# Second attention's 64x64 inverse: one group of eight head pairs, half of the products written to the other 64 partitions

### What is the reference?

```python
def iterative_inv(K, n_iter=6):
    denom = jnp.max(jnp.sum(K, axis=-2), axis=-1)[..., None, None]
    V = jnp.swapaxes(K, -1, -2) / denom
    for _ in range(n_iter):
        KV = K @ V
        V = 0.25 * V @ (13.0 * I - KV @ (15.0 * I - KV @ (7.0 * I - KV)))
    return V
...
kernel1 = softmax(q @ k_lm.T); kernel2 = softmax(q_lm @ k_lm.T); kernel3 = softmax(q_lm @ k.T)
SV = kernel1 @ iterative_inv(kernel2) @ (kernel3 @ v)
out = SV @ w_proj
```

### What was edited?

The two groups become one of all eight pairs. The products of pairs 0 to 3 stay on their partitions; those of pairs 4 to 7 land on the other 64, and pairs `s` and `s+4` are issued in turn, so that four consecutive matmuls address the four 64x64 tiles of the array. Each ScalarE copy of a square and each final VectorE addition is cut into three instructions (pairs 0 to 3 on 128 partitions, and pairs 4 to 7 twice on 64, read from one half and written to the other). VectorE's `uq` reads the copied square in SBUF in place of PSUM. `Q`, `uq` and `tm` each become one instruction for all eight pairs. The first step's factor 0.25 moves to other scales. `kT` becomes four 128x128 transposes, and `A` writes two banks of the ring, the second under the name `A+`. All order lists are written anew, those of the first attention too.

```diff
-        GROUPS = [(0, 4), (4, 8)]
+        GROUPS = [(0, NS)]
...
-        bank = [ctx.enter_context(nc.psum_tensor(f"b_bank{i}", [P, 512], fp32)) for i in range(8)]
-        I = bank[6:8]
+        bank = [ctx.enter_context(nc.psum_tensor(f"b_bank{i}", [P, 512], fp32)) for i in range(6)]
+        products = ctx.enter_context(nc.psum_tensor("b_inverse", [P, NS, P], fp32))
...
+        LOW, HIGH = slice(0, 64), slice(64, 128)
+        parts = [(slice(0, P), slice(0, 4), slice(0, P)), (LOW, slice(4, NS), HIGH), (HIGH, slice(4, NS), LOW)]
+        def lands(s, e):
+            return HIGH if (e == 1) == (s < 4) else LOW
...
 (VectorE, A)
-                    ring.emptied(V.tensor_tensor(
-                        out=aw[:, par, :, 0:M], in0=gb[:].rearrange("p (s m) -> p s m", m=M),
-                        in1=dinv[:, par].unsqueeze(2).broadcast_to([P, NS, M]), op=ALU.mult), n, item)
+                    for i, name in enumerate((item, "A+")):
+                        s = slice(i, NS, 2)
+                        ring.emptied(V.tensor_tensor(
+                            out=aw[:, par, s, 0:M], in0=ring.filled_bank(dve, n, name)[:, 0:4 * M].rearrange("p (s m) -> p s m", m=M),
+                            in1=dinv[:, par, s].unsqueeze(2).broadcast_to([P, 4, M]), op=ALU.mult), n, name)
 (VectorE, R)
-                    square = I[gr][:, 0:(b - a) * AW].rearrange("p (s m) -> p s m", m=AW)[:, :, k]
-                    V.scalar_tensor_tensor(out=uq[:, a:b, k], in0=aw[:, par, a:b, k], scalar=7.0,
-                                           in1=square, op0=ALU.mult, op1=ALU.subtract).then_inc(s_uq, 1)
+                    V.scalar_tensor_tensor(out=uq[:, a:b, k], in0=aw[:, par, a:b, k], scalar=7.0 * unit(i),
+                                           in1=sq[:, a:b, k], op0=ALU.mult, op1=ALU.subtract).then_inc(s_uq, 1)
 (VectorE, N)
-                    V.scalar_tensor_tensor(out=aw[:, par, a:b, k], in0=tm[:, a:b, k], scalar=15.0,
-                                           in1=prod[:, :, k], op0=ALU.mult, op1=ALU.add).then_inc(s_aw, 1)
+                    for half, heads, there in parts:
+                        V.scalar_tensor_tensor(out=aw[half, par, heads, k], in0=tm[half, heads, k], scalar=15.0,
+                                               in1=products[there, heads, k], op0=ALU.mult,
+                                               op1=ALU.add).then_inc(s_aw, 1)
 (ScalarE, R)
-                    A(sq[:, a:b, :], square, ACT.Copy, scale=0.25).then_inc(s_sqc, 1)
+                    for half, heads, there in parts:
+                        A(sq[half, heads, :], products[there, heads, 0:AW], ACT.Copy,
+                          scale=unit(i) ** 2).then_inc(s_sqc, 1)
 (TensorE, kT)
-                    for s in range(NS):
-                        for e in range(2):
-                            r = slice(64 * e, 64 * e + 64)
-                            last = mm(gb[r, s * M:(s + 1) * M], k2n[r, par, s, :], ident[r, r], start=True, stop=True)
+                    for s in range(4):
+                        last = nc.tensor.transpose(gb[:, s * P:(s + 1) * P], k2n[:, par, 2 * s:2 * s + 2, :], ident[:])
 (TensorE, R; N is changed alike)
-                    for s in range(a, b):
+                    for s in (0, 4, 1, 5, 2, 6, 3, 7):
                         for e in range(2):
                             r = slice(64 * e, 64 * e + 64)
-                            last = mm(I[gr][r, (s - a) * AW:(s - a + 1) * AW], aw[r, par, s, 0:M], aw[r, par, s, :],
+                            last = mm(products[lands(s, e), s, 0:AW], aw[r, par, s, 0:M], aw[r, par, s, :],
                                       start=True, stop=True)
```

More of the change, by code:

```diff
@@ L584, in claimed @@
                 yield n, f"bi{q}"
+        if x == "A":
+            yield n, "A+"
         kind = "score" if x[:5] == "score" else x[:2]
@@ L1214, in body @@
                     k = slice(0, AW) if i < ITERS - 1 else slice(M, AW)
-                    pool.wait_ge(s_sqc, step(n, i, gr))
+                    pool.wait_ge(s_sqc, len(parts) * step(n, i, gr))
                     nc.gpsimd.tensor_tensor(out=tm[:, a:b, k], in0=aw3[:, a:b, k], in1=sq[:, a:b, k],
@@ L1417, in body @@
                     if i == 0:
-                        ring.brought_out(act, n, ["A"] + [f"w{s}" for s in range(NS)])
+                        ring.brought_out(act, n, ["A", "A+"] + [f"w{s}" for s in range(NS)])
                     k = slice(0, AW) if i < ITERS - 1 else slice(M, AW)
                     if i > 0:
-                        act.wait_ge(s_aw, step(n, i - 1, gr))
+                        act.wait_ge(s_aw, len(parts) * step(n, i - 1, gr))
                     elif n > 0:
                         act.wait_ge(s_tm, step(n - 1, ITERS - 1, gr))
-                    A(aw3[:, a:b, k], aw[:, par, a:b, k], ACT.Copy, scale=3.25 / 15).then_inc(s_aw3, 1)
+                    A(aw3[:, a:b, k], aw[:, par, a:b, k], ACT.Copy, scale=13 * unit(i) / 15).then_inc(s_aw3, 1)
                 elif item[0] == "R":
@@ L1484, in body @@
                     pe.wait_ge(s_k2, (n + 1) * 7)
-                    pe.nop(nofuse=True)
-                    for s in range(NS):
-                        for e in range(2):
-                            r = slice(64 * e, 64 * e + 64)
-                            last = mm(gb[r, s * M:(s + 1) * M], k2n[r, par, s, :], ident[r, r], start=True, stop=True)
+                    for s in range(4):
+                        last = nc.tensor.transpose(gb[:, s * P:(s + 1) * P], k2n[:, par, 2 * s:2 * s + 2, :], ident[:])
                 elif item == "A":
+                    both = [gb, ring.claim(pe, n, "A+")]
                     ring.brought_out(pe, n, ["kT"], item)
                     pe.nop(nofuse=True)
-                    for s in range(NS):
+                    for s in range(4):
                         for e in range(2):
-                            r = slice(64 * e, 64 * e + 64)
-                            last = mm(gb[r, s * M:(s + 1) * M], k2T[r, s, :], k2T[r, s, :], start=True, stop=True)
+                            for i in range(2):
+                                r = slice(64 * i, 64 * i + 64)
+                                last = mm(both[i][64 * e:64 * e + 64, s * M:(s + 1) * M], k2T[r, 2 * s + e, :],
+                                          k2T[r, 2 * s + e, :], start=True, stop=True)
+                                if s == 3 and e == 1:
+                                    ring.filled(last, n, ("A", "A+")[i])
+                    return
                 elif item[:2] == "sc":
@@ L1544, in body @@
                     if i == 0 and gr == 0:
-                        ring.brought_out(pe, n, ["A"] + [f"w{s}" for s in range(NS)])
+                        ring.brought_out(pe, n, ["A", "A+"] + [f"w{s}" for s in range(NS)])
                     if i > 0:
-                        pe.wait_ge(s_aw, step(n, i - 1, gr))
+                        pe.wait_ge(s_aw, len(parts) * step(n, i - 1, gr))
                     elif n > 0:
-                        pe.wait_ge(s_aw, step(n - 1, ITERS - 1, gr))
+                        pe.wait_ge(s_aw, len(parts) * step(n - 1, ITERS - 1, gr))
                     a, b = GROUPS[gr]
                     pe.nop(nofuse=True)
-                    for s in range(a, b):
+                    for s in (0, 4, 1, 5, 2, 6, 3, 7):
                         for e in range(2):
                             r = slice(64 * e, 64 * e + 64)
-                            last = mm(I[gr][r, (s - a) * AW:(s - a + 1) * AW], aw[r, par, s, 0:M], aw[r, par, s, :],
+                            last = mm(products[lands(s, e), s, 0:AW], aw[r, par, s, 0:M], aw[r, par, s, :],
                                       start=True, stop=True)
@@ L1563, in body @@
                     pe.nop(nofuse=True)
-                    for s in range(a, b):
-                        c = slice((s - a) * AW + k.start, (s - a) * AW + k.stop)
+                    for s in (0, 4, 1, 5, 2, 6, 3, 7):
                         for e in range(2):
                             r = slice(64 * e, 64 * e + 64)
-                            last = mm(I[gr][r, c], sq[r, s, 0:M], uq[r, s, k], start=True, stop=True)
+                            last = mm(products[lands(s, e), s, k], sq[r, s, 0:M], uq[r, s, k], start=True, stop=True)
                     last.then_inc(s_pd, 1)
                 elif item == "Z":
-                    pe.wait_ge(s_aw, step(n, ITERS - 1, len(GROUPS) - 1))
+                    pe.wait_ge(s_aw, len(parts) * step(n, ITERS - 1, len(GROUPS) - 1))
                     pe.nop(nofuse=True)
@@ L1651 @@
[L1651 to L1660, removed]
@@ new lines @@
+        2.yT3 4.k1 3.weigh4 3.weigh5 3.weigh6 3.weigh7 4.wT 2.pj3 4.q1 3.turn8 3.turn9 3.turn10 3.yT0 3.score12 4.xb
+        4.v0 4.xbT 3.turn11 3.pj0 4.ckv 4.v1 3.turn12 3.turn13 3.turn14 3.weigh8 3.weigh9 3.weigh10 3.weigh11
+        4.score0 3.yT1 3.turn15 3.weigh12 3.weigh13 3.weigh14 3.weigh15 3.pj1 3.yT2 5.xT0 5.xT1 3.pj2 3.yT3 5.lc
```

(108 more changed lines are left out.)

430 lines of the change are left out of this document (155 added, 275 removed).

### Where does the old version spend its time?

One profiled execution on the slowest core, in us unless ns is written; L12 is line 12 of the kernel. 1 busy time (PEld: TensorE's weight loads), 2 busy tenths in 40 slices (PEclk: granted clock), 3 DMA queues, 4 the chain that ended last, 5 costly groups with the idle time before them and its releaser, 6 DMA issues. The chain is left out here.

```text
span 1145.2 us, 37794 instructions
## 1 busy us (share of the span) xinstructions
PE 988.4 (86%) x15437; PEld 721.7 (63%) x15437; DVE 775.2 (68%) x1967; ACT 619.5 (54%) x1387; POOL 480.6 (42%) x491
## 2 busy tenths in 40 slices
PE   6789889886998979887988998588799999886888
PEld 3466676663776666656676776456577677564653
DVE  4788898875655996766466566757665667666246
ACT  2456756681664664555665665347465576373530
POOL 1435345335535450066423346700754256526421
PEclk9799999998998989999999999779799999987999
DMA  9700000002221000012110101200122010201543
GB/s 314 247 2 3 3 2 3 3 3 102 85 80 58 25 21 14 3 38 73 44 54 12 38 26 31 60 1 2 57 75 70 25 44 12 74 12 47 162 130 102
DMA packets 51081, 61.76 MB, mean 54 GB/s; under 512 B 5600, under 2 KB 46176, under 8 KB 50912
## 3 DMA queue, kind: packets, MB, share of 16 engines
q1 hardware_dynamic: 43584, 42.51, 11.5%
q0 software_dynamic: 5760, 15.74, 4.3%
q10 hardware_dynamic: 1568, 1.09, 0.3%
HBM read 29.70 MB, written 29.62 MB: 52 GB/s over the span
## 5 line engine op out<-in xcount | busy, mean ns | idle before, releaser
L728 POOL TENSOR_TENSOR a_pr<-a_pr,a_smax 128x512 f32<-128x512 f32 x128 | 133.2, 1040 | 221.2 <-DVE a_smax L841 213.2
L1216 POOL TENSOR_TENSOR b_tm<-b_aw,b_sq 128x320 f32<-128x320 f32 (+1 forms) x96 | 74.3, 777 | 223.1 <-ACT b_sq L1431 217.9
L927 ACT ACTIVATE a_pr<-a_pr 128x512 f32<-128x512 f32 x128 | 78.7, 631 | 55.0 <-POOL a_pr L728 54.8
L835 DVE TENSOR_TENSOR a_pr<-a_bank,a_mask 128x512 f32<-128x512 f32 x128 | 83.2, 682 | 35.7 <-PE a_bank L1030 35.1
L1568 PE MATMUL b_bank<-b_uq,b_sq 64*64 64x80 f32 (+1 forms) x1536 | 75.4, 237 | 20.5 <-DVE b_uq L1323 17.8
L1555 PE MATMUL b_bank<-b_aw 64*64 64x80 f32 x1536 | 75.9, 242 | 19.9 <-DVE b_aw L1332 19.4
L933 ACT ACTIVATE a_pT<-a_bank 128x512 f32<-128x512 f32 x128 | 70.5, 599 | 34.9 <-PE a_bank L1039 28.3
L1205 POOL TENSOR_TENSOR b_pa<-b_pa,b_asum 128x512 f32<-128x512 f32 x64 | 67.1, 1049 | 50.6 <-DVE b_asum L1315 47.2
L1555 PEld LDWEIGHTS b_bank<-b_aw 64*64 64x64 f32 x1536 | 63.7, 140 | 38.9 <-issue 38.1
L1196 POOL TENSOR_TENSOR b_pa<-b_pa,b_amax 128x512 f32<-128x512 f32 x64 | 67.0, 1047 | 49.2 <-ACT b_pa L1403 42.3
L1568 PEld LDWEIGHTS b_bank<-b_uq,b_sq 64*64 64x64 f32 x1536 | 63.1, 140 | 38.3 <-issue 37.6
(11 more groups left out here) (233 smaller groups left out, 2352.5 us busy)
## 6 DMA issues: line engine op xcount, KB each, us to landing
f_xg<-rows_sorted SPq DMA_DIRECT2D x42, 256.0 KB, 3.0
results_sorted<-f_yg SPq DMA_DIRECT2D x42, 256.0 KB, 2.3
rows_sorted<-f_yg SPq DMA_DIRECT2D x2, 2944.0 KB, 19.3
X<-in_x SPq DMA_DIRECT2D x7, 512.0 KB, 11.4
out<-X SPq DMA_DIRECT2D x7, 512.0 KB, 3.4
experts_w<-in_e_wT SPq DMA_DIRECT2D x2, 1024.0 KB, 9.3
rows_sorted<-f_rows,f_pos POOLq DMA_INDIRECT x60
f_rows<-results_sorted,f_pos POOLq DMA_INDIRECT x60
```

Of the source, the lines that this page charges most:

```text
L728: nc.gpsimd.tensor_tensor(out=pr[:, u % AHEAD], in0=pr[:, u % AHEAD], in1=smax[:, u % AHEAD, :].unsqueeze(2).broadcast_to([P, HQ, KEYS]), ...
L835: pre.emptied(V_.tensor_tensor(out=pr[:, u % AHEAD], in0=gb[:].rearrange("p (h k) -> p h k", h=HQ), in1=mask[:, u // 4, :].unsqueeze(1).br ...
L927: nc.scalar.activation(pr[:, u % AHEAD], pr[:, u % AHEAD], ACT.Exp, scale=float(HD) ** -0.5)\
L1216: nc.gpsimd.tensor_tensor(out=tm[:, a:b, k], in0=aw3[:, a:b, k], in1=sq[:, a:b, k], op=ALU.subtract).then_inc(s_tm, 1)
```

### How fast was the old version?

| | before |
|---|---|
| median of 3 runs | 1145.73 us (1140.81 to 1148.81) |
| profiled execution: its own time / span | 1147.0 us / 1145.2 us |
| granted TensorE clock, mean | 0.942 of full speed |
| busy TensorE / VectorE / ScalarE / GpSimd | 988.4 / 775.2 / 619.5 / 480.6 us |
| weight loads of TensorE | 721.7 us |

### What did the forecast say?

The prediction took TensorE, about 85% busy, to set the pace. About 24 us saved on products and perhaps 3 on transposes, less 5 lost to the chain, left about 20 us kept: 1125 us, range 1095 to 1152.

### Faster or slower?

Run time went down by 2.7%.

The changed kernel takes 1118.85 us (median of 10 runs, 1108.93 to 1129.38) against 1148.94 us for the kernel before in the same comparison: ratio 0.9728, 95% interval 0.9693 to 0.9763. The ratios in this document leave out runs in a slower state (here one, 1129.38 us at a granted clock of 0.921), so they differ a little from the quotients of the medians. The profiled execution spans 1122.5 us, 22.7 us less than before.

What follows compares the result with a forecast made beforehand.

Steps and rivals of the forecast that it cites:

- 27 us saved on TensorE: Inverse's products: 8 ns off each of 3072 instructions, about 24 us, and perhaps 3 us from transposes replacing small kT products.
- 5 us lost to a longer chain of each inverse step: Inverse steps: chain grows from about 3.3 us for a group to about 6 us for all, costing 5 us.
- the lists it couldn't price: Rewritten order lists: given no size of their own, said to make up much of the range's width.
- TensorE sets the pace: Stretches where the change acts: TensorE busy 118.67 of 140 and 145.58 of 170 us, no other engine past 68%.
- Below a step of 29 ns: Inverse's products: four tiles run together, but steps shrink only from 37 to 29 ns, perhaps set by weight load.
- The added copy and addition: Each of 48 inverse steps: one more ScalarE copy and VectorE addition, 21 us per engine, partly repaid by merged instructions.
- Other batches' work stands between the steps: Second attention's inverse: 48 steps of about 6 us fill only about 290 of 590 us, other batches' work between.

### Why the time came out right for the wrong reasons

The main cause of the gain is the rewritten order lists, not the four tiles. With the old method left as it was, two tiles and two groups, the new lists alone took the kernel to 1103.8 us, 0.9634 of before (0.9572 to 0.9695), further than the change itself at 0.9728 (0.9693 to 0.9763). The method that the change brings, put on those lists, is worth nothing or costs a little: the intervals of the two totals just touch, and behind the first attention the profiles show 682.7 us for the old method and 696.1 us for the new.

The prediction said 1125 us from a sum of 27 us saved on TensorE, 5 us lost to a longer chain of each inverse step, and a remainder of about 20 us; the lists it couldn't price, and gave them only a wide range. Point by point:

- *TensorE sets the pace, so what it saves is worth most of its size.* This is the step that failed. With everything else of the change in place, two tiles against four differ by 53 us of busy time in the inverse's products (134.6 against 81.4), but by 16 us of the kernel's (1135.1 against 1118.9 us). The profiled spans differ by 12.2 us: TensorE's whole busy time fell by 36.4 us, as its other work took 17 us longer at a mean granted clock of 0.924 in place of 0.941, and its idle time grew by 24.2 us. Part of that idle time stands behind GpSimd: with four tiles VectorE's addition waits 14.6 us in all for GpSimd's combination, with two tiles for the products instead. A busy share of 85% was read as a bound. It was an average over stretches that TensorE bounds and stretches in which the inverse's chain does.
- *Below a step of 29 ns from one 64x64 instruction to the next something other than columns binds, so four tiles save only 24 us.* Wrong: the floor holds for two tiles and was taken for that of the whole array. With two tiles (the old method on the new lists) 32 instructions of 16 columns take 8.8/8 = 1.10 us, which after the last one's own 0.207 us is 28.8 ns a step, the same as in the groups of 16 that the prediction read. With four tiles they take 5.2/8 = 0.65 us, 14 ns a step. At 80 columns it is 35 ns (32 instructions in 1.32 us, the last one's own 0.229 us taken off) against 17.8 ns (0.78 us). At either width the step halves when twice as many tiles are in use, so the floor goes with the tiles in use and not with the array; what sets it, no run here shows.
- *The added copy and addition, 21 us on each of two engines with time to spare, cost about 5 us.* Wrong. With two tiles, taking the third copy and addition away is worth 16 us (1135.1 to 1119.1, 22 us in the stage itself), some half of their 48 x (0.43 + 0.44) = 42 us, and a fourth, added to the changed kernel, cost 37.7 us, nearly all of the same 42. Their engines are not full (57% and 72% busy), but each of these instructions stands in the chain from one product to the next, where time to spare on an engine hides only part of it or none.
- *Other batches' work stands between the steps of a chain of about 6 us.* The length was nearly right: in the changed kernel's last batch the first products of two steps start at 1032.46 and 1059.13 us, four steps apart, so 6.7 us a step. That other work fills the gaps was not: TensorE's idle time ahead of the inverse's products is 46.4 us in the changed kernel (40.4 before), 27.4 with two tiles and two copies, 10.9 with two groups on the same lists.
- *The rewritten lists, left without a price.* Those of the first attention are worth 13 us taken out of the changed kernel (1132.1) and 15 to 18 put into the old one (1131.0 against 1145.7 to 1148.9), the same within the runs' spread. Those of the second attention bring 23 us by the profiles and 27 by the total times (1131.0 to 1103.8). There the old method's products fall from 151.3 to 133.2 us, as both groups run back to back, and the idle time before them from 40.4 to 10.9 us. How much of the 23 us belongs to either was not tested apart.

So the forecast of 1125 us held by luck: two errors about the tiles cancelled (the four tiles took 53 us off the products, not 24, and were worth no more than the copies they need), and a term that was left out did the work.

The Trainium skill, "TensorEngine Tiling (Array Packing)", section "PSUM Bottleneck", says that tiling speeds up TensorE but not the emptying of PSUM, which can become the limit. The runs point the same way: the 16 us that the four tiles gave (1135.1 to 1118.9) are what the third copy out and the third addition cost (1135.1 against 1119.1), though neither of the two engines that empty PSUM is full.

What stays open: why one group of eight pairs costs some 13 us against two groups on the same lists, as far as that difference is clear of the spread. The waiting ahead of the products grows by 16.5 us (10.9 to 27.4), which fits, but the merged instructions, the transposes and the second bank for `A` were not taken apart. Nor was the new method tried on lists of the old kind, or the old one on lists made for it anew.
